# A vision tower on one core: float32r products in the embedding and in both attentions, the attentions in a new order

## The chip, the cores and the metric

The kernel runs on one core of a Trainium2 chip, as one launch. The metric is the device time of that launch in microseconds. The core has five engines that run side by side, each with its own instruction stream: PE (TensorE, matmuls and transposes), DVE (VectorE), ACT (ScalarE), POOL (GpSimd) and SP (SyncE, which here issues the DMA transfers). They meet at semaphores only. An engine takes its instructions in the order in which they are written; one that waits holds up all that stand behind it.

## The reference

128 images of 3 x 224 x 224 in float32 pass through a small vision tower of width 192 with 12 heads of 16. All of it is float32.

1. **Tokens.** An image is read as 196 rows of 768 numbers; a matmul with W_map (768 to 192) and a bias gives 196 tokens. A class token goes in front (197 rows), a position table is added. A layer norm over the whole image (one mean and one variance for 197 x 192 numbers, then weights and biases for each entry) gives x.
2. **Plain attention.** q, k and v come from x by small matmuls for each head. `softmax(q k / 4) v`, over all 197 tokens, is added to the tokens.
3. **Causal attention.** q, k, v = h @ W_qkv; token x sees tokens up to x alone; the result goes through W_out and b_out, is added to h, and a layer norm over the 192 numbers of a token follows.
4. **Soft mixture of 64 slots.** The tokens are normed, logits against 64 slots give two softmaxes (over the tokens and over the slots); each slot's mean token runs through its own two-layer network (192 to 768 to 192); the slots' results are mixed back to the tokens, added, and a last layer norm follows.

## The kernel before, in words

`build` runs five passes one after the other, each over all images: `embed_pass`, `attend_pass` plain (tiles named `a_`), `attend_pass` causal (`c_`), `route_and_experts` (routing, then the slots' networks), `combine_pass`. Between passes everything lies in scratch tensors in HBM.

A pass is a software pipeline. `pipeline` (L117) calls a `step(c)` for every image number c and a few more to drain; in one step an engine works on several images at once, each some steps behind c: `b5 = c - 5` is the image that entered five steps ago. An `Event` is a semaphore that counts what is done; `wait_ge(ev.sem, ev.at(image))` waits until that image has passed. The order of the work is the order in which these lines are written for each engine: nothing else schedules it. Tiles have two places (`parity`) or four (`place`), and an engine that would write a place again waits for its readers.

**Embedding** (L175 to L447). SP loads an image's rows (98 partitions, two halves of 768). PE turns them with twelve transposes (L421) into three PSUM tiles; ACT copies two of these (L304) and DVE one (L354) into `ptT`. A step later PE multiplies `ptT` with `wmap`, twelve float32 matmuls in two accumulations (L399), into `tokp`. DVE adds the position table and sums (L349); a matmul with a constant matrix gives every partition the mean (L428); ACT squares (L310), a second constant matmul sums the squares (L444), ACT takes the root (L321), DVE the reciprocal and the norm (L373, L376, tile `xn`). A step later again PE turns x (L408), ACT copies it (L300, `xT`), PE makes q and k (L434) and v (L438). q and k are split for the attention into three bf16 parts: ACT writes the high one (L172), DVE the remainder from PSUM (L366), POOL the middle and the low one from the remainder (L281, L283).

**Attention** (L450 to L902). In a step, six rounds k = 0 to 5 go over the 12 heads. For image c-2, PE makes query-side scores in bf16 (L764), which DVE only reduces to a maximum for each query and head (L710). For c-3 PE turns the maxima (L830), DVE and POOL split them into three bf16 rows (L715, L717, L600, L602), and SP copies these with three transfers (L556) into the rows under the queries, so that the key-side scores come out with the maximum already taken off. For c-4 PE makes those key-side scores (L794; it waits for the three transfers in front of the first round), ACT takes the exponential (L662) and PE multiplies with the values in three groups of four heads (L809, float32), which ACT copies out (L677, L681). For c-5 PE turns the outputs (L899) and DVE divides by the sums (L737, L739). For c-6 the rows are turned back (L846), ACT copies them (L666, `hT`), and PE projects in float32: in the plain pass q, k (L863) and v (L873) of the next attention, in the causal one the output (L854). In the causal pass a masking matmul in bf16 stands in front of each score matmul: on the query side L761, on the key side L782 and L790. The pipeline is six steps deep.

**Routing** (L905 to L1208) is a pipeline of ten steps with many small instructions. PE issues in each step three matmuls whose result nobody reads (`keep_warm`, L1156), one at the step's head, one ahead of `yp`, one ahead of `lgp`, and 24 of them once at the start.

## Time and profile before

| what | us |
|---|---|
| median of three runs shown (5302.35 to 5529.85) | 5401.76 |
| the profiled execution | 5288.51 |
| its span, first to last instruction | 5286.5 |
| PE busy in the span | 4968.5 (94%) |
| PE weight loads | 4268.8 (81%) |
| DVE busy | 3312.5 (63%) |
| ACT busy | 2771.0 (52%) |
| POOL busy | 1829.6 (35%) |

The profile's mean granted clock of TensorE is 0.959 of full speed. A busy time adds the lengths of instructions, from start to end; matmuls overlap, so PE's time for a row of matmuls is read from start to start. The profile is of one execution; its time and the three runs shown differ by up to 4.6%.

### The profile page before, as it was taken

Reading aid. Unit: us, or ns where it says so; the run is one execution under the profiler, and the core shown is the slowest. Engines: PE = TensorE matmul, PEld = TensorE weight load, DVE = VectorE, ACT = ScalarE, POOL = GpSimd, SP = SyncE. Lnnn points to the kernel's source line nnn. Section 1 sums busy time; section 2 is a strip of 40 time slices with the busy share of each in tenths; the row PEclk is TensorE's granted clock in tenths of the full one; section 3 lists DMA queues with packets and bytes.
Section 4 is the critical chain, followed back from the end, with each engine's and each line's share of the span. In section 5 each row is a group of like instructions: output and inputs, shape, how many; then the busy total and the mean of one; then the engine's idle time right before and its main releaser. Section 6 shows DMA issues by size and latency. Waiting matters only on the chain. (4 is left out here: it accounts for less than half of the span.)

```text
span 5286.5 us, 158284 instructions
## 1 busy us (share of the span) xinstructions
PE 4968.5 (94%) x48885; PEld 4268.8 (81%) x48951; DVE 3312.5 (63%) x9371; ACT 2771.0 (52%) x7044; POOL 1829.6 (35%) x2821
## 2 busy tenths in 40 slices
PE   8999999889999999999997999999999888879988
PEld 7999999867777777777776888888888666669975
DVE  4555555466666666666655666666666578870057
ACT  3444444345555555555553555555555478874445
POOL 2333333323333333333331222222222256651135
PEclk9999999989999999999997999999999899999965
DMA  5777777666766666666755666666666323339977
GB/s 141 174 174 173 175 173 173 160 128 151 152 151 152 151 151 152 151 152 151 151 118 114 133 129 133 129 133 130 132 130 132 76 81 86 88 89 271 276 219 232
DMA packets 701721, 789.04 MB, mean 149 GB/s; under 512 B 362639, under 2 KB 514989, under 8 KB 701646
## 3 DMA queue, kind: packets, MB, share of 16 engines
q1 hardware_dynamic: 701646, 788.10, 64.0%
q8 instruction: 40, 0.66, 0.1%
q14 instruction: 35, 0.29, 0.0%
HBM read 518.50 MB, written 265.72 MB: 148 GB/s over the span
## 5 line engine op out<-in xcount | busy, mean ns | idle before, releaser
L710 DVE TENSOR_REDUCE a_mx<-a_sq 99x2 f32<-99x394 f32 x1536 | 798.6, 562 | 171.5 <-PE a_sq L764 166.0
L710 DVE TENSOR_REDUCE c_mx<-c_sq 99x2 f32<-99x198 f32 (+1 forms) x1536 | 656.6, 462 | 259.5 <-PE c_sq L764 245.3
L662 ACT ACTIVATE a_ex<-a_sk 99x792 f32<-99x792 f32 (+1 forms) x768 | 639.6, 833 | 207.8 <-PE a_sk L794 176.4
L662 ACT ACTIVATE c_ex<-c_sk 99x792 f32<-99x792 f32 (+1 forms) x768 | 511.8, 666 | 331.6 <-PE c_sk L794 227.0
L399 PE MATMUL e_tokp<-e_wmap,e_ptT 128*99 128x192 f32 x3072 | 531.6, 330 | 1.0 <-ACT e_ptT L304 1.0
L399 PEld LDWEIGHTS e_tokp<-e_wmap,e_ptT 128*99 128x99 f32 x3072 | 492.8, 167 | 2.6 <-ACT e_ptT L304 1.3
L764 PE MATMUL a_sq<-a_ks,a_qs 96*99 96x198 bf16 x3072 | 431.9, 255 | 39.3 <-DVE a_vx L694 27.8
L761 PE MATMUL c_sq<-c_maskb,c_identb 99*99 99x198 bf16 x1536 | 381.4, 260 | 41.0 <-DVE c_bout L700 27.4
L794 PE MATMUL a_sk<-a_qs,a_ks 99*99 99x198 bf16 (+1 forms) x3072 | 408.0, 254 | 6.8 <-issue 6.8
L764 PE MATMUL c_sq<-c_ks,c_qs 96*99 96x99 bf16 (+1 forms) x3072 | 413.4, 230 | 0.0
L600 POOL CAST c_mxp<-c_mxr 12x198 bf16<-12x198 f32 x128 | 43.4, 339 | 1027.6 <-DVE c_mxr L717 1027.6
L863 PE MATMUL a_work<-a_hT,a_wqkv 96*96 96x198 f32 x2048 | 390.0, 333 | 4.5 <-DVE a_rest L725 2.5
L281 POOL CAST e_parts<-e_rest 96x396 bf16<-96x396 f32 x256 | 172.8, 675 | 630.6 <-DVE e_rest L366 630.6
L794 PEld LDWEIGHTS a_sk<-a_qs,a_ks 99*99 99x99 bf16 (+1 forms) x3072 | 298.4, 127 | 99.5 <-issue 72.7
L764 PEld LDWEIGHTS a_sq<-a_ks,a_qs 96*99 96x99 bf16 x3072 | 297.9, 127 | 76.4 <-DVE a_mx L710 41.4
L725 DVE SCALAR_TENSOR_TENSOR a_rest<-a_work,a_parts 96x396 f32<-96x396 f32 x256 | 145.1, 567 | 330.6 <-ACT a_parts L172 330.6
L809 PE MATMUL a_pvp<-a_ex,a_vx 99*32 99x198 f32 (+1 forms) x6144 | 341.1, 339 | 0.5 <-issue 0.5
L300 ACT COPY e_xT<-e_xtp 96x396 f32<-96x396 f32 x128 | 62.3, 487 | 522.1 <-PE e_xtp L408 522.1
L863 PEld LDWEIGHTS a_work<-a_hT,a_wqkv 96*96 96x96 f32 x2048 | 316.8, 164 | 15.3 <-DVE a_rest L725 3.8
L764 PEld LDWEIGHTS c_sq<-c_ks,c_qs 96*99 96x99 bf16 x3072 | 325.4, 128 | 0.0
L621 POOL CAST a_parts<-a_rest 96x396 bf16<-96x396 f32 x256 | 131.7, 514 | 531.8 <-DVE a_rest L725 531.8
L809 PE MATMUL c_pvp<-c_ex,c_vx 99*32 99x198 f32 (+1 forms) x6144 | 274.8, 296 | 0.1
(182 smaller groups left out, 11602.3 us busy)
## 6 DMA issues: line engine op xcount, KB each, us to landing
e_patches<-in_x SPq DMA_DIRECT2D x128, 588.0 KB
x_w<-in_fc SPq DMA_DIRECT2D x128, 576.0 KB, 5.8
scr_qk<-e_parts SPq DMA_DIRECT2D x128, 445.5 KB
scr_qk<-a_parts SPq DMA_DIRECT2D x128, 445.5 KB
scr_tv<-e_tv SPq DMA_DIRECT2D x128, 297.0 KB
a_tv<-scr_tv SPq DMA_DIRECT2D x128, 297.0 KB
scr_tv<-a_res SPq DMA_DIRECT2D x128, 297.0 KB
c_tv<-scr_tv SPq DMA_DIRECT2D x128, 297.0 KB
```

The costliest lines, as they stand in the source:

```text
L281: pool.tensor_copy(parts[:, b.place, i, :, place_of(i, 1)], rest[:, u, i]).then_inc(middle.sem, 1)
L300: nc.scalar.copy(xT[0:CH, u], xtv).then_inc(x_copied.sem, 1)
L399: mm = nc.tensor.matmul(tokp[:, t], ptT[:, w, k, t * TT:(t + 1) * TT], wmap[:, k], start=(k == 0), stop=(k == KC - 1))
L621: pool.tensor_copy(parts[:, b.parity, i, :, place_of(i, 1)], rest[:, i]).then_inc(middle.sem, 1)
L662: nc.scalar.activation(to, of, ACT.Exp).then_inc(exped.sem, 1)
L710: nc.vector.reduce_max(mx[:, b2.parity, qt, h:h + 2], sq[f % 2][:, :, 0:width], AX.X).then_inc(maxed.sem, 1)
L725: nc.vector.scalar_tensor_tensor(out=rest[:, i], in0=onT, scalar=SCALES[i], in1=parts[:, b6.parity, i, :, place_of(i, 0)], op0=ALU.mult, o ...
L761: nc.tensor.matmul(bank[:, :, qt * TT:(qt + 1) * TT], identb[:], mask_of(0, 2), start=True, stop=False, skip_group_check=True)
L764: mm = nc.tensor.matmul(bank[:, j, 0:keys], qs[0:STACK, b.place, h + j, qt * TT:(qt + 1) * TT], ks[0:STACK, b.place, h + j, 0:keys], start ...
L794: mm = nc.tensor.matmul(buf[0:rows, a, j * SP:(j + 1) * SP], ks[:, b.place, h, kt * TT:kt * TT + rows], qs[:, b.place, h, :], start=not ca ...
L809: mm = nc.tensor.matmul(to, vx[0:rows, b.place, kt, G * g + j, :], of, start=(kt == 0), stop=(kt == 1), skip_group_check=causal)
L863: mm = nc.tensor.matmul(onT[:, o], wqkv[:, h, i * D + o * CH:i * D + (o + 1) * CH], hT[:, h], start=(h == 0), stop=(h == 1))
```

## The change

In words, by pass:

- **Embedding.** The host hands the images over already turned (128 partitions, six blocks of 198 columns, the first and the last column zero), so PE's twelve transposes and the copies of their results go. Each image is split into two float32r tiles: ACT copies all of it to `image_hi`, and `image_lo` is the image less that, the first four blocks on DVE (the last instruction of its step), the last two on POOL (the first of its step). `wmap` is split once. PE makes three products in place of one, high x low, low x high, high x high: 36 matmuls. `tokp` has two tiles, v its own.
- **Both attentions.** Nine steps deep for six. h is split by POOL into float32r high and low parts, the weights once by DVE, and the projections are three products each. The value products of groups 0 and 1 run together, a step after their exponentials; one copy takes both. The maxima are turned in round 1. In the causal pass the key-side masking matmuls go, and POOL sets the masked exponentials to zero (`affine_select`), once a round. SP's order is new.
- **Routing.** Six unread matmuls a step for three.

The core of the diff:

```diff
@@ embed_pass: SP, POOL, ACT, DVE
                 if c.inside(n):
-                    sp.wait_ge(turned.sem, turned.at(c - 4))
-                    sp.dma_start(patches[:, c.place], A["x"][c.number].rearrange("(t p) i -> p t i", t=2)).then_inc(loaded.of(c), 16)
+                    sp.wait_ge(image_low_v.sem, image_low_v.at(c - 4))
+                    sp.wait_ge(image_low_p.sem, image_low_p.at(c - 4))
+                    sp.dma_start(images[:, c.place], A["x"][c.number]).then_inc(loaded.of(c), 16)
...
+                if c.inside(n):
+                    pool.wait_ge(image_high.sem, image_high.at(c))
+                    pool.wait_ge(embedded.sem, embedded.at(c - 2))
+                    m.hold(pool)
+                    pool.tensor_tensor(image_lo[:, u, SPLIT:KC], images[:, c.place, SPLIT:KC],
+                                       image_hi[:, u, SPLIT:KC].bitcast(F32), ALU.subtract).then_inc(image_low_p.sem, 1)
...
                 if c.inside(n):
-                    for i in range(2):
-                        act.wait_ge(turned.sem, turned.at(c, i + 1))
-                        nc.scalar.copy(ptT[:, u, 2 * i:2 * i + 2, 1:1 + PATCHES], tpp[i][:]).then_inc(turned_a.sem, 1)
+                    act.wait_ge(loaded.of(c), loaded.at(c))
+                    act.wait_ge(embedded.sem, embedded.at(c - 2))
+                    nc.scalar.copy(image_hi[:, u], images[:, c.place]).then_inc(image_high.sem, 1)
...
                     nc.vector.scalar_tensor_tensor(out=xn[:, w], in0=xc[:, w], scalar=st[:, w, 5:6], in1=lnb[:],
                                                    op0=ALU.mult, op1=ALU.add).then_inc(normed.sem, 1)
+                if c.inside(n):
+                    dve.wait_ge(image_high.sem, image_high.at(c))
+                    dve.wait_ge(embedded.sem, embedded.at(c - 2))
+                    nc.vector.tensor_tensor(image_lo[:, u, 0:SPLIT], images[:, c.place, 0:SPLIT],
+                                            image_hi[:, u, 0:SPLIT].bitcast(F32), ALU.subtract).then_inc(image_low_v.sem, 1)
@@ embed_pass: PE (b1 = c - 1)
-                    pe.wait_ge(turned_a.sem, turned_a.at(b1))
-                    pe.wait_ge(turned_v.sem, turned_v.at(b1))
-                    pe.wait_ge(tokens.sem, tokens.at(b1 - 1))
+                    pe.wait_ge(image_low_v.sem, image_low_v.at(b1))
+                    pe.wait_ge(image_low_p.sem, image_low_p.at(b1))
+                    pe.wait_ge(tokens.sem, tokens.at(b1 - 2))
                     for t in range(2):
...
+                        for i, (of, by) in enumerate(((image_hi, wmap_lo), (image_lo, wmap_hi), (image_hi, wmap_hi))):
+                            for k in range(KC):
+                                mm = nc.tensor.matmul(tokp[w][:, t], of[:, w, k, t * TT:(t + 1) * TT], by[:, k],
+                                                      start=(i == 0 and k == 0), stop=(i == 2 and k == KC - 1))
@@ attend_pass: POOL, in round k
+                    pool.wait_ge(exped.sem, exped.at(b4, k + 1))
+                    m.hold(pool)
+                    pool.affine_select(late, late, [[0, G], [1, TT]], ALU.is_ge, 0.0, base=0,
+                                       channel_multiplier=-1).then_inc(masked.sem, 1)
...
+                    if b7.inside(n) and k == 4:
+                        u = b7.parity
+                        pool.wait_ge(h_copied.sem, h_copied.at(b7))
+                        pool.wait_ge(h_used.sem, h_used.at(b7 - 2))
+                        m.hold(pool)
+                        pool.tensor_copy(h_hi[:, u], hT[:, u]).then_inc(h_high.sem, 1)
+                        pool.wait_ge(h_high.sem, h_high.at(b7))
+                        pool.tensor_tensor(h_lo[:, u], hT[:, u], h_hi[:, u].bitcast(F32), ALU.subtract).then_inc(h_low.sem, 1)
@@ attend_pass: PE, in round k, behind the two score groups
+                        if b5.inside(n):
+
+                            pe.wait_ge(v_spread.sem, v_spread.at(b5))
+                            if causal:
+                                pe.wait_ge(masked.sem, masked.at(b5))
+                            else:
+                                pe.wait_ge(exped.sem, exped.at(b5))
+                                pe.wait_ge(finished.sem, finished.at(c - 9))
+                            pe.wait_ge(o_copied.sem, o_copied.at(b5 - 1))
+                            value_products(b5, (0, 1))
+                        if b6.inside(n):
+                            pe.wait_ge(o_normed.sem, o_normed.at(b6, 1))
+                            turn_outputs(b6, 1)
+                    if k == 1:
+                        if b3.inside(n):
+                            pe.wait_ge(maxed.sem, maxed.at(b3))
+                            pe.wait_ge(o_normed.sem, o_normed.at(b6))
...
+                                mm = nc.tensor.transpose(mxT[:, t * TT:(t + 1) * TT], mx[:, b3.parity, t], ident[0:TT, 0:TT])
+                            mm.then_inc(max_turned.sem, 1)
+                        if b5.inside(n):
+                            pe.wait_ge(o_copied.sem, o_copied.at(b5, 1))
+                            value_products(b5, (2,))
...
+                    if k == 2 and b8.inside(n) and not causal:
+                        pe.wait_ge(h_low.sem, h_low.at(b8))
...
+                        rows_from(b8, qT, 0).then_inc(q_done.sem, 1)
...
+                    if k == 4 and b8.inside(n) and not causal:
+                        pe.wait_ge(left.sem, left.at(b8, 1))
+                        tokens_from(b8, vp, 2 * D).then_inc(v_done.sem, 1)
...
+                        pe.wait_ge(o_copied.sem, o_copied.at(b5))
+                        turn_outputs(b5, 0)
@@ the projections (called in rounds 2 to 4; rows_from is alike, with 198 columns)
+            PRODUCTS = ((h_hi, w_lo), (h_lo, w_hi), (h_hi, w_hi))
...
+            def tokens_from(b, to, at):
+
+                for t in range(2):
+                    for p, (of, by) in enumerate(PRODUCTS):
+                        for h in range(2):
+                            mm = nc.tensor.matmul(to[:, t], of[:, b.parity, h, t * TT:(t + 1) * TT], by[:, h, at:at + D],
+                                                  start=(p == 0 and h == 0), stop=(p == 2 and h == 1))
+                return mm
@@ route_pass (three places alike)
-                keep_warm(1)
+                keep_warm(2)
```

POOL does its other work of a step in this order in the new attention: round 1 the addition of the tokens (image c-6), round 2 the spreading of the values and the maxima's middle and low parts (c-3), rounds 3 and 5 the q and k parts (c-8, plain pass), round 4 the split of h (c-7); in the causal pass the round's mask stands ahead of each. DVE turns to the maxima's split at round 2, ahead of that round's two reductions. SP issues in a step: the stores of image c-9, the values of c-1, the tokens of c-4, the maxima's three transfers of c-3, the six query and key transfers of c. As before, PE's first key-side score of image c-4 waits for that image's maxima's transfers.

## Rows read from the trace of the kernel before

**Rows 1.** Busy by stage: stretch, length; PE, PEld, DVE, ACT, POOL (counts); clock; DMA share; GB/s.

```profile
20.00:1045.00 1025.00, 1011.34 (x7936) 999.10 (x7936) 573.10 (x1288) 421.83 (x1282) 390.42 (x512) 0.99 0.69 168
1060.00:2800.00 1740.00, 1677.78 (x16896) 1341.26 (x16896) 1149.99 (x2563) 978.97 (x1664) 660.11 (x1024) 0.98 0.67 146
2815.00:4190.00 1375.00, 1351.92 (x17536) 1144.57 (x17536) 938.67 (x2438) 698.01 (x1280) 302.58 (x512) 0.99 0.61 127
...
5073.00:5286.00 213.00, 179.36 (x507) 134.98 (x505) 163.77 (x704) 118.90 (x256) 122.53 (x127) 0.50 0.80 236
```

**Rows 2.** Timeline, one embedding step, PE: start, length (us), line, operation, tiles, count.

```profile
500.04 4.12 PE L399 MATMUL e_tokp<-e_wmap,e_ptT 128*99 128x192 f32 x24
504.00 0.51 PE L408 MATMUL e_xtp<-e_ident,e_xn 99*96 99x99 f32 x4
...
507.87 0.55 PE L399 MATMUL e_tokp<-e_wmap,e_ptT 128*99 128x192 f32 x2
```

**Rows 3.** Timeline, the same step, the other engines; in brackets idle before, releaser.

```profile
499.90 0.57 DVE L366 SCALAR_TENSOR_TENSOR e_rest<-e_qp,e_parts 96x396 f32<-96x396 f32 x1 [0.89 <-ACT e_parts L172]
...
501.26 0.87 POOL L283 TENSOR_TENSOR e_parts<-e_rest,e_parts 96x396 bf16<-96x396 f32 x1
...
501.52 1.03 DVE L376 SCALAR_TENSOR_TENSOR e_xn<-e_xc,e_st,e_lnb 99x384 f32<-99x384 f32 x1
...
504.54 0.49 ACT L300 COPY e_xT<-e_xtp 96x396 f32<-96x396 f32 x1 [4.06 <-PE e_xtp L408]
...
506.22 0.45 ACT L310 ACTIVATE e_junk<-e_tv,e_st 99x192 f32<-99x192 f32 x1 [0.42 <-DVE e_st L357]
506.22 0.62 DVE L359 SCALAR_TENSOR_TENSOR e_xc<-e_tv,e_st,e_lnw 99x384 f32<-99x384 f32 x1
...
507.12 0.48 ACT L172 ACTIVATE e_parts<-e_qp 96x396 bf16<-96x396 f32 x1
```

**Rows 4.** Groups by line and shape: count | busy us, mean ns | idle, releaser.

```profile
L662 ACT ACTIVATE a_ex<-a_sk 99x792 f32<-99x792 f32 x384 | 320.4, 834 | 109.9 <-PE a_sk L794 109.9
...
L621 POOL CAST a_parts<-a_rest 96x396 bf16<-96x396 f32 x256 | 131.7, 514 | 531.8 <-DVE a_rest L725 531.8
...
L1450 DVE TENSOR_TENSOR o_z<-o_zp,o_h 99x768 f32<-99x768 f32 x64 | 61.3, 958 | 46.7 <-PE o_zp L1481 28.9 <-ACT o_res L1432 17.6
```

**Rows 5.** Timeline, plain attention, PE, a little over one step.

```profile
1899.81 0.34 PE L830 MATMUL a_work<-a_ident,a_mx 99*12 99x99 f32 x2 [0.16 <-DVE a_on L739]
...
1907.28 1.46 PE L873 MATMUL a_pvp<-a_wqkv,a_hT 96*99 96x192 f32 x8
1908.58 0.51 PE L794 MATMUL a_sk<-a_qs,a_ks 99*99 99x198 bf16 x4
1908.93 0.51 PE L764 MATMUL a_sq<-a_ks,a_qs 96*99 96x198 bf16 x4
...
1912.95 0.34 PE L830 MATMUL a_work<-a_ident,a_mx 99*12 99x99 f32 x2 [0.16 <-DVE a_on L739]
```

**Rows 6.** Timeline, causal attention, all engines, a little over one step.

```profile
3499.99 0.48 ACT L666 COPY c_hT<-c_work 96x396 f32<-96x396 f32 x1 [0.21 <-PE c_work L846]
...
3500.16 2.34 SPq L556 DMA_DIRECT2D c_qs<-c_mxp  x3
...
3502.11 0.71 PE L809 MATMUL c_pvp<-c_ex,c_vx 99*32 99x198 f32 x16
...
3502.76 0.37 PE L782 MATMUL c_sk<-c_maskb,c_identb 99*98 99x396 bf16 x1
...
3510.31 0.52 POOL L602 TENSOR_TENSOR c_mxp<-c_mxr,c_mxp 12x198 bf16<-12x198 f32 x1
...
3510.55 0.48 ACT L666 COPY c_hT<-c_work 96x396 f32<-96x396 f32 x1 [0.21 <-PE c_work L846]
```

**Rows 7.** Timeline, routing: a store's issue and the instruction that waits for it.

```profile
4450.90 0.49 SPq L999 DMA_DIRECT2D scr_mix<-r_cT  x1
...
4452.90 0.67 DVE L1092 TENSOR_SCALAR r_h<-r_hp,r_mv,r_st 99x192 f32<-99x192 f32 x2 [0.58 <-DMA scr_mix<-r_cT]
```

More of the change, by code:

```diff
@@ L24 @@
 BF16 = mybir.dt.bfloat16
+F32R = mybir.dt.float32r
 ALU = mybir.AluOpType
@@ L268, in _ @@
         def _(pool):
-            for e in (middle, low):
+            for e in (middle, low, image_low_p):
                 e.seed(pool)
@@ L288, in _ @@
         def _(act):
-            for e in (turned_a, squares, std, x_copied, high):
+            for e in (image_high, squares, std, x_copied, high):
                 e.seed(act)
@@ L588, in _ @@
         def _(pool):
-            for e in (max_mid, max_low, v_spread, added, middle, low):
+            for e in (max_mid, max_low, v_spread, added, masked, h_high, h_low, middle, low):
                 e.seed(pool)
@@ L610, in step @@
-                b = c - 6
-                if b.inside(n) and not causal:
-                    for i in range(2):
-                        pool.wait_ge(left.sem, left.at(b, i + 1))
-                        if i:
-                            pool.wait_ge(low.sem, low.at(b, i))
-                        elif (c - 3).inside(n):
-                            pool.wait_ge(v_spread.sem, v_spread.at(c - 3))
-                        else:
-                            pool.wait_ge(added.sem, added.at(b))
-                        m.hold(pool)
-                        pool.tensor_copy(parts[:, b.parity, i, :, place_of(i, 1)], rest[:, i]).then_inc(middle.sem, 1)
-                        pool.wait_ge(middle.sem, middle.at(b, i + 1))
-                        pool.tensor_tensor(parts[:, b.parity, i, :, place_of(i, 2)], rest[:, i],
-                                           parts[:, b.parity, i, :, place_of(i, 1)], ALU.subtract).then_inc(low.sem, 1)
@@ L642, in _ @@
+            pipeline(pool, n, DEPTH, R, step)
         @block.scalar
@@ L675, in step @@
-                    if b5.inside(n) and k == 0:
-                        act.wait_ge(summed.sem, summed.at(b5, 3))
-                        nc.scalar.copy(ot[:, b5.parity, 2], pv).then_inc(o_copied.sem, 1)
-                    if b4.inside(n) and k in (2, 4):
-                        g = k // 2 - 1
-                        act.wait_ge(summed.sem, summed.at(b4, g + 1))
-                        nc.scalar.copy(ot[:, b4.parity, g], pv).then_inc(o_copied.sem, 1)
-            pipeline(act, n, 6, R, step)
+                    if b8.inside(n) and not causal:
+                        if k in (3, 4):
+                            i = k - 3
+                            done, p = ((q_done, qT), (k_done, kT))[i]
+                            act.wait_ge(stored.of(b8 - 2), stored.at(b8 - 2))
+                            act.wait_ge(done.sem, done.at(b8))
+                            split_high(nc.scalar, parts[:, b8.parity, i, :, place_of(i, 0)], p, SCALES[i]).then_inc(high.sem, 1)
+                        if k == 5:
+                            act.wait_ge(v_done.sem, v_done.at(b8))
+                            nc.scalar.copy(res[:, b8.place, 1], vp).then_inc(finished.sem, 1)
@@ L684, in _ @@
+            pipeline(act, n, DEPTH, R, step)
         @block.vector
@@ L720, in step @@
-                    if b6.inside(n):
-                        if k in (2, 3) and not causal:
-                            i = k - 2
-                            dve.wait_ge(high.sem, high.at(b6, i + 1))
-                            dve.wait_ge(low.sem, low.at(b6 - 1, i + 1))
-                            nc.vector.scalar_tensor_tensor(out=rest[:, i], in0=onT, scalar=SCALES[i],
-                                                           in1=parts[:, b6.parity, i, :, place_of(i, 0)], op0=ALU.mult,
+                    if b8.inside(n):
+                        if k in (3, 4) and not causal:
+                            i = k - 3
+                            dve.wait_ge(high.sem, high.at(b8, i + 1))
+                            dve.wait_ge(low.sem, low.at(b8 - 1, i + 1))
+                            nc.vector.scalar_tensor_tensor(out=rest[:, i], in0=(qT, kT)[i], scalar=SCALES[i],
+                                                           in1=parts[:, b8.parity, i, :, place_of(i, 0)], op0=ALU.mult,
@@ L742, in _ @@
[L742 removed]
+            pipeline(dve, n, DEPTH, R, step)
         @block.tensor
         def _(pe):
[L746 removed]
+            for e in (scored_q, max_turned, scored_k, summed, o_turned, h_turned, projected, q_done, k_done, v_done):
                 e.seed(pe)
```

485 lines of the change are left out of this document (236 added, 249 removed).

## The prediction, made before the changed kernel was run

> **What bounds the kernel now.** I read the busy shares by stage first. One launch runs five stages in turn; in the embedding PE is busy 1011 of 1025 us, in the plain attention 1678 of 1740, in the causal one 1352 of 1375, all near full clock [rows 1]. Then the order of one image on each engine. An embedding step lasts 7.83 us and opens with 24 instructions of the embedding product (a float32 matmul is two) in 3.96 us, 0.165 each [rows 2]. The reader should see that PE never waits there, while DVE's last work of a step, the normalisation, ends 6.4 us after that product: it lies under the next step's product [rows 2, 3]. A plain-attention step is 13.14 us [rows 5], a causal one 10.56 [rows 6]. So less PE work helps as long as no new ring of waits is longer than PE's own work. That is the whole question here.
>
> The sum is made against the profiled execution, 5288.5 us (span 5286.5). It lies 2.1% under the median shown, 5401.8, so the executions differ by as much as the change may.
>
> **Price of a float32r matmul.** No row shows one. Four bf16 matmuls of 198 columns take 0.35 us, 0.0875 each; a float32 instruction of 192 columns takes 0.163 (eight in 1.30) [rows 5]. These are the ends, 0.08 to 0.165. I take 0.085, the bf16 row, because the split into high and low parts makes three single products where float32 had two double instructions.
>
> **Embedding.** Removed: twelve PE transposes an image, the copies of their results. Product: 36 x 0.085 = 3.1 us for 3.96. Added: ACT makes image_hi (1188 elements), DVE image_lo (792), POOL the rest (396). PE's own work falls to about 3.1 + 3.87 - 1.0 = 6.0 us (3.87 is what follows the product now [rows 2]; the twelve go at the float32 price a column, 98 columns). But the order closes a ring. DVE does image_lo of image c as the *last* thing of a step, behind the normalisation of image c-1; that needs the variance, which needs the embedding of c-1; and PE's embedding of c waits for image_lo of c. What was hidden under the next product now stands in front of it. Around the ring, from the end of the product:
> - xT copy starts 0.54 later and lasts 0.49 [rows 2, 3]; ACT then runs image_hi. 792 elements take 0.83 [rows 4] and 396 take 0.49 [rows 3], so 1188 take 1.17: it ends at 2.1.
> - The squares follow; the q split starts 0.90 behind their start and lasts 0.48 [rows 3]: 3.45.
> - DVE from the q remainder to the start of the normalisation 1.62, which lasts 1.03 [rows 3]: 6.1. The two PSUM remainders and the copy of v stand in that 1.62.
> - image_lo, 792 elements: an addition of 768 takes 0.96 [rows 4], the 384 of xc 0.62 [rows 3], which would be 1.25: 1.0 to 1.3 alone.
> - What POOL does to it: the normalisation has the shape of xc and takes 1.03 for 0.62 while POOL subtracts [rows 3]. POOL's two splits will be running again, so 0.1 to 0.7 more. I take 1.4 in all, started 0.1 before the normalisation's end as its neighbours are: 7.4, and 0.1 to PE.
>
> The Trainium skill, SBUF — State Buffer, section "SBUF: two separate sides", has a rule that speaks against this change: the port pair that DVE and GpSimd share is an exclusive lock, and a DVE instruction with two SBUF inputs, as image_lo is, loses to a GpSimd one that began first and waits for all of it. By that image_lo waits out a whole subtraction, 0.87, and the sum would be 5700. The trace agrees as far as it goes: 1.03 for 0.62, less than a whole one.
>
> Step: 3.1 + 7.5 = **10.6 us** (10.2 to 11.2) for 7.83: +2.78 x 128 = **+356 us** (+303 to +431). Loading the image (608 KB for 588) lies a step ahead and is covered.
>
> **Plain attention.** q, k, v: eight float32 instructions each, v in 1.30 [rows 5], q and k 1.34 by columns; now twelve at 0.085 to 0.0875, 1.05, 1.05 and 1.02. That is 0.86 us less. Two groups of value products run behind each other, saving one drain of about 0.2. PE then has about 10.9 us of issue (by columns it issues 11.9 now and waits 1.2; less 1.06). Walking the new step, these waits stay: maxima's transposes behind the normalised rows 0.15, h's transposes behind the maxima's remainder 0.15, v behind the q remainder 0.1, the second query fill behind DVE's last reduction 0.3. So **11.6 us** (11.2 to 12.2) for 13.14: -1.54 x 128 = **-197 us** (-120 to -248). POOL gains h_hi and h_lo, cast and subtraction, 0.51 and 0.87 [rows 3, 4]; it has 6.5 us of work in the step and they are due a step later, so nothing. SP's reordered transfers wait at the step's head for the low parts of image c-9, done 2 us in, then go on: nothing.
>
> **Causal attention.** Removed: the mask matmuls of the key scores (nine) and 0.3 of the projection; PE issue falls by 1.3 us. Added: six masks on POOL, 396 elements each. None is in the trace; a cast of 396 takes 0.51, a subtraction 0.87 [rows 3, 4]. I take 0.6, nearest the cast, as it reads one operand; nothing excludes more. Here another ring is longer than PE's work. The maxima of image c-3 are turned later (k=1 instead of k=0), and POOL splits them behind mask 2, which waits for exp 2. From a step's first key score, by columns: keys and queries 0.35 + 0.36, two value groups at 0.65 [rows 6], output transposes 0.33, keys and queries 0.54, wait and transposes of the maxima 0.5, a value group 0.65, keys 0.35: 4.4. Then exp 0.25 + 0.83, mask 0.6, spreading the values 0.65 with its gap, the maxima's middle and low 0.95 (the low one is 0.52 [rows 6]): 7.7. SP issues three transfers in 2.34 [rows 6], the third 1.6 in, and a transfer lands 2.0 after its issue [rows 7]: 11.3. The next step's first key score waits for it: 11.3 to 11.7, with 0.4 for POOL's waits. I take **11.7** (10.5 to 12.2) for 10.56: +1.14 x 128 = **+146 us** (-8 to +210).
>
> **The rest.** Both attentions run three more steps of filling and draining, most of them short: +20 (10 to 40). Routing: three more unread matmuls an image, 0.22 us each by columns. One stands where PE waits for DVE anyway; two push back the transposes whose copy SP stores, and DVE waits for that store [rows 7]: two steps of ring, +0.1 each: +13 (0 to +80). Changed constants, +3.
>
> **Sum:** 5288 + 356 - 197 + 146 + 20 + 13 + 3 = 5629, say **5630 us**, 4.2% over the median shown and 6.5% over the profiled execution.
>
> **Rivals.**
> - *The clock falls in the embedding's gaps.* PE would work 6.0 of 10.6 us with one gap of about 4. In the last stage, where PE works in short bursts, the granted clock is 0.50, the lower level of 1.2 GHz, throughout [rows 1]. At it the product takes 6.2: +3.1 x 128 = +397 at worst, half of it likelier, 5830. Against it: the gap may be too short. The Trainium skill, TensorE: Matmul & The Clock Gate, HAM oscillation, says that waits between bursts make each burst start slow; the trace's last stage agrees. Chance 0.18.
> - *The causal ring isn't there* (the transfer lands while other work stands in front), and PE's work sets that stage: 10.56 stays or gets a little shorter, and the plain stage reaches 11.3: 5630 - 150 - 40 = 5440. Chance 0.16.
> - *A faster kernel: image_lo comes early enough.* If DVE reached it less than 3.5 us behind the product, before PE finishes q, k and v, PE would set the embedding at 6.0 plus about 0.9 of waits, 6.9: -118 instead of +356, so 5155, and 5010 without the causal ring. For it: PE's sum. Against: DVE's order is fixed in the code, and it waits for the variance. Chance 0.08.
> - *float32r does not run at the single price*, and the change does not cut PE's work at all: 0.08 more for 36 matmuls in the embedding (+365) and in the plain attention (+365), about +60 in the causal one: 6420. Chance 0.06.
>
> **How the numbers follow.** My forecast has 0.52. Two per cent around the median is 5294 to 5510, about what a measurement of this kernel can tell from no change. Faster: the third rival, 0.08. Within: the second, and a little of the forecast's own lower edge, 0.20. Slower: the rest, 0.72. The range: the terms' lower bounds do not all fall together, but the second rival belongs in it, so 5420; above, the clock rival and executions slower than the profiled one, as before, give 5960. That leaves out the fast case, the dear float32r and the worst clock, 0.2.
>
> **What would show it.** Embedding: image_lo directly ahead of each product, PE idle some 4 us a step, 10.6 us between products. Plain: 11.6 us between the maxima's transposes. Causal: PE waiting for the maxima's transfer at the step's first key score. Matmuls of 192 columns 0.085 apart. I am wrong if PE is busy through the embedding step, or if float32r spaces are 0.16.

## The result, and the profile after

The changed kernel takes **6047 us** (median of ten runs, 6041 to 6052); the kernel before 5402 (ten runs, 5289 to 5530). The ratio is **1.137 [1.132, 1.142]**; it is taken against those executions of the kernel before that lie near its profiled one, since in the others its clock was lower (more on that at the routing experiment). The forecast was 5630, slower, with a range up to 5960: the sign is right, the size is not. The profiled execution took 6061.67 us, span 6058.9, which is 772 more than before.

Busy time by stage in the changed kernel, in the columns of [rows 1], with the stages in the same order (routing, which [rows 1] leaves out, is the fourth):

```profile
20.00:1645.00 1625.00, 1127.25 (x7936) 1079.58 (x7936) 628.73 (x1288) 446.15 (x1154) 634.46 (x640) 0.77 0.44 106
1655.00:3245.00 1590.00, 1517.33 (x18432) 1292.67 (x18432) 1154.32 (x2565) 933.48 (x1536) 835.65 (x1280) 0.98 0.78 161
3255.00:4955.00 1700.00, 1515.11 (x16896) 1261.81 (x16896) 931.95 (x2441) 645.83 (x1152) 883.60 (x1536) 0.81 0.48 103
4965.00:5510.00 545.00, 517.01 (x4059) 367.84 (x4122) 454.76 (x2296) 426.31 (x2171) 313.51 (x511) 1.00 0.28 81
5836.00:6058.00 222.00, 181.44 (x512) 136.88 (x512) 164.14 (x704) 118.89 (x256) 123.61 (x128) 0.50 0.79 229
```

The reader should look at the clock first. Before it was 0.98 or more in the three long stages; now it is 0.77 in the embedding and 0.81 in the causal attention, and 0.98 in the plain one. Of TensorE's two levels, 2.4 and 1.2 GHz, PE had the lower one for nearly half of the embedding. From the start of one image's step to the next, averaged over the stage without its first and last five steps, a step takes 12.59 us in the embedding (7.85 before), 11.95 in the plain attention (13.16), 12.88 in the causal one (10.56) and 4.18 in routing (4.14).

One embedding step in the changed kernel, as a timeline (what answers to [rows 2] and [rows 3]):

```profile
704.31 0.88 POOL L294 TENSOR_TENSOR e_parts<-e_rest,e_parts 96x396 bf16<-96x396 f32 x1
704.42 1.19 DVE L386 SCALAR_TENSOR_TENSOR e_xn<-e_xc,e_st,e_lnb 99x384 f32<-99x384 f32 x1
...
705.14 1.73 POOL L292 CAST e_parts<-e_rest 96x396 bf16<-96x396 f32 x1
705.53 0.97 DVE L391 TENSOR_TENSOR e_image_lo<-e_images,e_image_hi 128x792 fp32r<-128x792 f32 x1
...
706.64 1.31 PE L415 MATMUL e_tokp<-e_wmap_lo,e_image_hi 128*99 128x192 f32 x6 [3.54 <-DVE e_image_lo L391]
...
707.74 1.20 PE L415 MATMUL e_tokp<-e_wmap_hi,e_image_lo 128*99 128x192 f32 x6
...
708.74 1.07 PE L415 MATMUL e_tokp<-e_wmap_hi,e_image_hi 128*99 128x192 f32 x6
...
709.66 0.70 PE L415 MATMUL e_tokp<-e_wmap_lo,e_image_hi 128*99 128x192 f32 x6
...
710.73 0.70 PE L415 MATMUL e_tokp<-e_wmap_hi,e_image_hi 128*99 128x192 f32 x6
...
718.47 1.31 PE L415 MATMUL e_tokp<-e_wmap_lo,e_image_hi 128*99 128x192 f32 x6 [3.49 <-DVE e_image_lo L391]
```

The normalisation is followed at once by `image_lo`, and `image_lo` by the product: PE idles 3.54 us ahead of it, as the ring was described. But then the product's six-matmul rows take 1.1, 1.0 and 0.92 us from start to start (0.15 to 0.18 a matmul) and only after that 0.53 (0.09). The first half of the product runs at about half the rate. By groups (instructions | busy us, mean ns of one | idle before):

```profile
L415 PE MATMUL e_tokp<-e_wmap_lo,e_image_hi 128*99 128x192 f32 x1434 | 281.9, 359 | 411.2 <-DVE e_image_lo L391 411.2
...
L436 PE MATMUL e_qp<-e_xT,e_wqkv 97*96 97x198 f32 x476 | 108.0, 349 | 0.5
```

The q matmuls, which come behind the product, are at their old length; 0.35 us was what they took before as well. The stretch ahead of the clock's fall in that step, and the one behind it, in the columns above:

```profile
699.40:706.00 6.60, 3.38 (x28) 2.98 (x26) 4.50 (x10) 3.46 (x9) 3.22 (x4) 1.00 0.23 79
706.20:709.40 3.20, 2.76 (x16) 2.77 (x17) 0.30 (x1) 0.00 (x0) 1.55 (x2) 0.50 0.20 61
```

PE waits from 703.10 to 706.64, and the granted clock goes from 1.00 to 0.50 at 706.1. So the clock falls in the wait, and what stands first behind the wait pays. Between 60 and 1600 us all 123 waits of this kind (3.0 to 3.5 us) have a fall in them.

The plain attention (what answers to [rows 5]), PE alone:

```profile
2401.35 0.41 PE L853 MATMUL a_pvp<-a_h_hi,a_w_lo 96*96 96x198 f32 x2
2401.60 0.35 PE L853 MATMUL a_pvp<-a_h_lo,a_w_hi 96*96 96x198 f32 x2
...
2402.34 0.35 PE L853 MATMUL a_pvp<-a_h_hi,a_w_hi 96*96 96x198 f32 x2
2402.53 0.51 PE L821 MATMUL a_sk<-a_qs,a_ks 99*98 99x198 bf16 x4
...
2411.23 0.33 PE L899 MATMUL a_work<-a_ident,a_mx 99*12 99x99 f32 x2
...
2423.13 0.33 PE L899 MATMUL a_work<-a_ident,a_mx 99*12 99x99 f32 x2
```

Between the maxima's transposes lie 11.90 us. Pairs of float32r matmuls of 198 columns start 0.18 to 0.19 us apart. From the first pair to the second it is 0.25, so that twelve take 1.18; but the first matmul's start stands only 0.03 us behind the one before it, so that part of the 1.18 belongs to the work before.

The causal attention (what answers to [rows 6]), first the key scores of a round at half the rate, then a step at full rate:

```profile
3901.16 0.90 PE L821 MATMUL c_sk<-c_qs,c_ks 99*99 99x198 bf16 x4
```

```profile
3922.22 0.55 PE L821 MATMUL c_sk<-c_qs,c_ks 99*99 99x198 bf16 x4 [1.13 <-DMA c_qs<-c_mxp]
...
3925.59 0.33 PE L899 MATMUL c_work<-c_ident,c_mx 99*12 99x99 f32 x2 [0.26 <-DVE c_on L740]
...
3926.34 0.35 DVE L754 SCALAR_TENSOR_TENSOR c_mxr<-c_work,c_mxp 12x198 f32<-12x198 f32 x1
...
3928.08 0.55 POOL L624 TENSOR_SCALAR_AFFINE_SELECT c_ex<-c_ex 99x396 f32<-99x396 f32 x1 [0.90 <-ACT c_ex L701]
...
3928.58 0.50 POOL L643 COPY c_vx<-c_val 99x384 f32<-99x384 f32 x1
...
3929.45 0.52 POOL L650 TENSOR_TENSOR c_mxp<-c_mxr,c_mxp 12x198 bf16<-12x198 f32 x1
...
3930.00 2.34 SPq L592 DMA_DIRECT2D c_qs<-c_mxp  x3
...
3933.72 0.55 PE L821 MATMUL c_sk<-c_qs,c_ks 99*99 99x198 bf16 x4 [1.15 <-DMA c_qs<-c_mxp]
```

At full rate the ring reads as forecast: from the first key score to the transposes 3.4 us, to the issue of the transfers 7.8, to their landing 11.5, and the next key score waits 1.15 us for them. At 3901 the same four key-score matmuls take 0.90 us where they take 0.55 at 3922. The 47 steps in which all key scores run at full rate take 11.5 us on the mean (11.3 to 11.9), the eleven with all of them at half rate 16.2, the rest lie between. Not every wait brings the clock down: of 88 waits of 1.05 to 1.4 us ahead of a step's first key score, 49 have a fall in them or within 1.5 us behind them. It can last long: behind the wait that ends at 3894 the granted clock is 0.50 up to 3911, though PE never waits in that time.

### The profile page after: what moved, and what is told of

It reads as the page before. It is cut to its first block and busy times, and to the rows that moved or that the text cites. A ratio compares the mean times of both kernels' runs of the same rounds, so it can differ in the third digit from the quotient of the medians.

```text
span 6058.9 us, 163645 instructions
## 1 busy us (share of the span) xinstructions
PE 5166.4 (85%) x50192; PEld 4443.5 (73%) x50260; DVE 3369.5 (56%) x9376; ACT 2694.5 (44%) x6660; POOL 2829.2 (47%) x4229
## 5 line engine op out<-in xcount | busy, mean ns | idle before, releaser
L624 POOL TENSOR_SCALAR_AFFINE_SELECT c_ex<-c_ex 99x396 f32<-99x396 f32 (+1 forms) x768 | 420.4, 548 | 756.0 <-ACT c_ex L701 755.9
L415 PE MATMUL e_tokp<-e_wmap_lo,e_image_hi 128*99 128x192 f32 x1536 | 302.2, 360 | 462.4 <-DVE e_image_lo L391 434.5
L415 PEld LDWEIGHTS e_tokp<-e_wmap_lo,e_image_hi 128*99 128x99 f32 x1536 | 262.5, 267 | 473.0 <-DVE e_image_lo L391 333.8
L284 POOL TENSOR_TENSOR e_image_lo<-e_images,e_image_hi 128x396 fp32r<-128x396 f32 x128 | 131.7, 1029 | 859.7 <-ACT e_image_hi L315 859.7
L362 DVE SCALAR_TENSOR_TENSOR e_tv<-e_tokp,e_posb 99x384 f32<-99x384 f32 x128 | 71.4, 558 | 739.4 <-PE e_tokp L415 739.4
L799 PE MATMUL c_sq<-c_ks,c_qs 96*99 96x99 bf16 (+1 forms) x3072 | 481.5, 257 | 0.0
L799 PEld LDWEIGHTS c_sq<-c_ks,c_qs 96*99 96x99 bf16 x3072 | 386.2, 149 | 0.0
L292 POOL CAST e_parts<-e_rest 96x396 bf16<-96x396 f32 x256 | 283.8, 1109 | 126.9 <-DVE e_rest L376 126.9
L821 PE MATMUL c_sk<-c_qs,c_ks 99*99 99x198 bf16 x1536 | 244.2, 290 | 110.0 <-DMA c_qs<-c_mxp 98.1
L836 PE MATMUL c_pvp<-c_ex,c_vx 99*32 99x198 f32 (+1 forms) x6144 | 320.7, 355 | 5.5 <-issue 3.4
```

Of the source, the lines that this page charges most:

```text
L284: pool.tensor_tensor(image_lo[:, u, SPLIT:KC], images[:, c.place, SPLIT:KC], image_hi[:, u, SPLIT:KC].bitcast(F32), ALU.subtract).then_inc ...
L292: pool.tensor_copy(parts[:, b.place, i, :, place_of(i, 1)], rest[:, u, i]).then_inc(middle.sem, 1)
L362: nc.vector.scalar_tensor_tensor(out=tv[:, b.place, 0], in0=tokp[w][:], scalar=1.0, in1=posb[:], op0=ALU.mult, op1=ALU.add, accum_out=st[: ...
L415: mm = nc.tensor.matmul(tokp[w][:, t], of[:, w, k, t * TT:(t + 1) * TT], by[:, k], start=(i == 0 and k == 0), stop=(i == 2 and k == KC - 1))
L624: pool.affine_select(late, late, [[0, G], [1, TT]], ALU.is_ge, 0.0, base=0, channel_multiplier=-1).then_inc(masked.sem, 1)
L799: mm = nc.tensor.matmul(bank[:, j, 0:keys], qs[0:STACK, b.place, h + j, qt * TT:(qt + 1) * TT], ks[0:STACK, b.place, h + j, 0:keys], start ...
```

## The experiments

A ring is here a chain of waits that leads from one step's work back to the same work in the next, so that a step cannot be shorter than the chain. My theory after the result: both rings are there about as long as forecast, and the clock falls in the waits that they make. The rivals: float32r work itself pulls the clock down; the rings are longer than thought and the clock is a bystander; POOL and DVE hold each other up. Stages run one after the other, so each is read by its own step.

**1. `image_lo` early.** ACT makes `image_hi` at the head of its step, and DVE `image_lo` behind `xc`:

```diff
 # ACT: image_hi ahead of the copy of xT;  DVE:
                 nc.vector.scalar_tensor_tensor(out=xc[:, w], ...)
+                nc.vector.tensor_tensor(image_lo[:, u, 0:SPLIT], ...)
                 ...
                 nc.vector.scalar_tensor_tensor(out=xn[:, w], ...)
-                nc.vector.tensor_tensor(image_lo[:, u, 0:SPLIT], ...)
```

> Against the changed kernel, only the embedding differs: ACT makes image_hi first in its step, ahead of the copy of the transposed rows, and DVE makes image_lo right behind xc instead of last. Theory (the ring over image_lo, and a clock that falls in the gap it makes): the product no longer waits for image_lo, PE works almost throughout, the embedding step falls from 12.59 to 6.9 us (6.5 to 7.5), the stage's granted clock is above 0.97, the other stages stay; the run takes 6060 - 5.7 x 128 = 5330 us. Rival (float32r matmuls are slow or pull the clock down by themselves, whatever the order): PE sets a step of 9.5 us or more and the clock stays under 0.85. Rival (DVE or POOL, working against each other, bound the step): image_lo is still late, 9 to 10 us a step.

Measured: 5356 us; the embedding step 7.15, the other stages as in the changed kernel. Busy times of most of that stage, in the columns above, and then PE's waits there (us in total, times, longest):

```profile
100.00:900.00 800.00, 730.27 (x6943) 694.98 (x6944) 588.46 (x1121) 419.41 (x1009) 471.13 (x560) 1.00 0.73 192
```

```profile
PE e_statp L430 <- DVE e_tv L362: 43.2, 118, 0.4
PE e_qp L436 <- ACT e_xT L315: 28.3, 75, 0.8
```

No wait for `image_lo` is left, and the same float32r matmuls run at the full clock. That float32r pulls the clock down, or that DVE and POOL bound the step at 9 us, falls.

**2. The ring kept, the gap filled.**

```diff
                 if b1.inside(n):
+                    for _ in range(12):
+                        nc.tensor.matmul(unread[:], fill[:, 0:128], fill[:, 128:640], start=True, stop=True)
                     pe.wait_ge(image_low_v.sem, image_low_v.at(b1))
```

> Against the changed kernel, twelve unread bf16 matmuls of 512 columns (2.6 us at the full clock) stand on PE in the embedding ahead of the wait for image_lo, where PE idles 3.5 us a step; the order is the same, the ring stays. Theory (ring of 10.6 us plus a clock that falls in the gap): the granted clock of the stage rises from 0.77 to over 0.95 and the step falls from 12.59 to 10.6 us (10.3 to 11.0); the run takes 6060 - 2.0 x 128 = 5805 us. Rival (the ring is 12.6 us long by DVE, ACT and POOL alone and the clock is a bystander): the clock rises and the step stays at 12.4 to 12.7. Rival (the unread matmuls come in the product's way): over 12.7.

Measured: 5780 us; the embedding step 10.43, clock 1.00. The stage's busy times, and the product and q by groups as above:

```profile
100.00:1300.00 1200.00, 1054.38 (x8396) 837.83 (x8510) 563.40 (x1152) 398.31 (x1035) 572.79 (x576) 1.00 0.50 131
```

```profile
L420 PE MATMUL e_tokp<-e_wmap_lo,e_image_hi 128*99 128x192 f32 x1380 | 170.1, 259 | 94.2 <-DVE e_image_lo L394 94.2
...
L441 PE MATMUL e_qp<-e_xT,e_wqkv 97*96 97x198 f32 x460 | 104.4, 349 | 0.4
```

More work on PE makes the stage 2.16 us a step shorter. The product's matmuls go from 359 to 259 ns, q stays at 349. What is left of the wait, 94.2 us in 115 steps or 0.82 each, brings no fall. This splits the embedding's loss: 10.43 - 7.85 = 2.58 us are the ring, 12.59 - 10.43 = 2.16 the clock.

**3. The same in the causal attention.**

```diff
                         if k == 0:
+                            pe.wait_ge(exped.sem, exped.at(b4 - 1, 5))
+                            for _ in range(16):
+                                nc.tensor.matmul(sk[0][:, 0, 396:512], fill[:, 0:TT], fill[:, 128:244], start=True, stop=True)
                             pe.wait_ge(max_in_place.of(b4), max_in_place.at(b4))
```

They write into the spare end of a score tile, hence the first wait.

> Against the changed kernel, sixteen unread bf16 matmuls of 116 columns (about 0.9 us) stand on PE in the causal attention ahead of the wait for the maxima's transfer, with which a step begins; nothing else moves. Theory (ring of 11.5 us, which the steps at full clock show, plus a clock that falls in that wait): the clock of the stage rises from 0.82 to over 0.95 and the step falls from 12.88 to 11.5 us (11.3 to 11.8); the run takes 6060 - 1.4 x 128 = 5880 us. Rival (the fall comes of something else in the step than this wait, the projection in float32r or the lost mask matmuls): the clock stays near 0.82 and the step at 12.6 to 13.2.

Measured: 5844 us; the causal step 11.33, no key score at half rate any more. The timeline around a step's head, and the stage's busy times:

```profile
3922.24 2.34 SPq L593 DMA_DIRECT2D c_qs<-c_mxp  x3
...
3924.65 0.98 PE L878 MATMUL c_sk<-c_fill 128*99 128x116 bf16 x16
...
3925.76 0.34 PEld L823 LDWEIGHTS c_sk<-c_qs,c_ks 99*99 99x99 bf16 x4 [0.27 <-DMA c_qs<-c_mxp]
```

```profile
3300.00:4650.00 1350.00, 1265.64 (x17619) 1064.13 (x17617) 845.74 (x2264) 595.14 (x1071) 822.75 (x1430) 1.00 0.56 122
```

0.98 us of unread matmuls stand in the wait, and the transfers still land 3.5 us behind their issue. So the ring is 11.33 - 10.56 = 0.77 us of the loss and the clock 12.88 - 11.33 = 1.55. By the changed kernel's own steps at full rate, 11.5, it would be about 1.0 and 1.3.

**4. The causal ring cut.**

```diff
 # POOL, round 2
+                    <split of the maxima: middle and low part>
                     mask(k)
                     <spreading of the values>
-                    <split of the maxima: middle and low part>
```

> Against the changed kernel, POOL in the causal attention splits the maxima ahead of mask 2 and of the spreading of the values, some 2.7 us sooner; in the plain attention it does so ahead of the spreading alone. Theory (the ring over the maxima's transfer): the step's first key score no longer waits for the transfer, PE sets the step, the clock goes back over 0.95 and the causal step falls from 12.88 to 10.4 us (10.1 to 10.9), the plain one stays at 11.9; the run takes 6060 - 2.5 x 128 = 5740 us. Rival (POOL's masks, six of 0.55 us, are the ring, not the transfer): the wait moves to the value products for the masks or to the next image's exponentials, and the step stays over 11.5. Rival (the clock falls without the wait too): the transfer is in time, and the step stays over 12.

Measured: 5783 us; the causal step 10.74, clock 0.99. PE's waits in that stage:

```profile
PE c_pvp L837 <- POOL c_ex L624: 48.8, 116, 0.6
PE c_work L900 <- DVE c_on L741: 31.0, 121, 0.3
PE c_sq L797 <- DVE c_mx L763: 25.4, 120, 0.2
```

The wait for the transfer is gone and with it the clock's fall, with nothing unread added. What the step now waits for longest is the one that the first rival named, POOL's masks, 48.8 us in some 121 steps or 0.40 each, but that is too little to keep it over 11.5. Without it the step would be 10.34, near the 10.4 expected; experiment 6 takes it away.

**5. Both orders together.** The edits of 1 and 4 in one kernel.

> Against the changed kernel: image_hi first on ACT and image_lo behind xc on DVE in the embedding, and POOL's split of the maxima ahead of mask 2 in the causal attention, the two edits that were run alone. Theory (each stage had its own ring, and the clock fell only in their waits): the gains add, embedding step 7.15 us, plain 11.92, causal 10.74, granted clock over 0.98 in all three; 6060 - 5.44 x 128 - 2.14 x 128 = 5090 us (5070 to 5120), under the profiled execution of the kernel before (5288) by some 4%. Rival (a stage's clock or its transfers depend on what the stage before did): one of the steps is off by over 0.2 us, and the sum with it.

Measured: 5145 us (5142 to 5152), 2.7% under the profiled execution of the kernel before (5289), but 55 us over what was expected. The plain and the causal step are 12.00 and 10.74; the embedding step is 7.52 for 7.15, at a clock of 0.96. From one step's q to the next, nine of its 127 steps take 10.0 us, the others 7.3. Such a step as a timeline:

```profile
241.19 1.18 ACT L311 CAST e_image_hi<-e_images 128x1188 fp32r<-128x1188 f32 x1 [3.33 <-DMA e_images<-in_x]
...
242.28 0.48 ACT L315 COPY e_xT<-e_xtp 96x396 f32<-96x396 f32 x1
...
242.88 0.91 PE L436 MATMUL e_qp<-e_xT,e_wqkv 97*96 97x198 f32 x4 [0.92 <-ACT e_xT L315]
...
243.63 1.30 PE L436 MATMUL e_kp<-e_xT,e_wqkv 97*96 97x198 f32 x4
...
244.72 1.53 PE L441 MATMUL e_vp<-e_wqkv,e_xT 97*99 97x96 f32 x8
...
246.63 1.29 PE L415 MATMUL e_tokp<-e_wmap_lo,e_image_hi 128*99 128x192 f32 x6
...
250.71 0.70 PE L415 MATMUL e_tokp<-e_wmap_hi,e_image_lo 128*99 128x192 f32 x6
```

ACT's `image_hi`, now in front, waits 3.33 us for the image's transfer and holds the copy of the transposed rows up behind it; PE waits 0.92 us for the copy, just behind its usual 0.42 for the mean. The granted clock falls 1 us later: k takes 1.30 us for the usual 0.83, v 1.53 for 0.86, and half of the product runs slow, so that the step is 2.7 us longer than the others. Most such waits cost nothing more: of the stage's 52 waits of 0.5 to 1.33 us for the copy, ten have a fall within 1.9 us behind them (0.76 to 1.33 us long), 42 have none (up to 1.03 us). In the run alone (1.) no step behind the first five was over 7.7 us, and PE's waits for that copy came to 28.3 us in the stage for 45.8 here: a margin that one execution keeps and another doesn't.

**6. Masks by group.** The value products of the first two groups wait for four masks, not six:

```diff
-                                pe.wait_ge(masked.sem, masked.at(b5))
+                                pe.wait_ge(masked.sem, masked.at(b5, 4))
                             value_products(b5, (0, 1))
 ...
+                                pe.wait_ge(masked.sem, masked.at(b5))
                             value_products(b5, (2,))
```

> As the run with both orders, and in the causal attention the first two groups of value products wait for four of POOL's six masks instead of all six; the third group waits for the rest. Theory (with the maxima in time, PE's longest wait of a step is the one for POOL's masks, 0.40 us of 10.74 by its trace): that wait goes, the causal step is 10.35 us (10.25 to 10.55), the total 5040 us (5015 to 5075). Rival (POOL works 6.9 us of the 10.7, but the last mask is late because exp 6 is late; the third group's wait takes the place of the first's): the step stays at 10.6 to 10.75.

Measured: 5078 us (5070 to 5088). The causal step is 10.25, under the 10.56 of the kernel before, and PE waits for no mask; the rival falls. The sum was missed by the embedding's steps of 10 us again (ten of them).

**7. The routing's part alone.** The kernel before with `keep_warm(2)` for `keep_warm(1)` in the three places.

> The kernel before with six unread matmuls an image in routing instead of three, the one small part of the change by itself. Theory (they stand beside PE's waits, and push two transposes back by 0.1 us at most): the routing step is 4.18 us for 4.14, the total 5 us more in the profiled execution, no difference by its times, and the spread of the kernel before, 5289 to 5530 us from run to run, stays. Rival (that spread comes from a clock that falls in the routing in some executions, and the unread matmuls hold it): the runs lie within 1% of one another near 5295 us, 1.5 to 2.5% under the median of the kernel before.

Measured: 5298 us (5294 to 5312, six runs); the routing step 4.18, the profiled execution 5300, 12 us over that of before. Routing itself, from its first instruction to the first of the slots' networks, takes 562.3 us for 555.7; the other 5 us lie in stages that the edit doesn't touch. So the part costs some 7 us, as this theory said (+5), and half of the prediction's 13. But the runs also lie within 0.4% of one another, while the kernel before, in the same comparison, had 5292 to 5529 at a mean granted clock of 0.958 down to 0.894: the rival's forecast of the times. That the clock falls in routing there was not seen.

**8. `image_lo` early on DVE alone.** As 6, but ACT keeps the changed kernel's order.

> As the run with the masks by group, but ACT keeps the changed kernel's order (the copy of the transposed rows, then image_hi); of the embedding only DVE's order is other, image_lo behind xc. In the runs with image_hi first, some 18 of 127 embedding steps took 10 us: image_hi waited for the image's transfer, held the copy of the transposed rows up behind it, PE waited up to 1.4 us for that, and the next product ran at half the clock. Theory (image_hi in front of the copy is the fault): image_hi ends 2.1 us behind the product, image_lo at 3.6, near PE's end of v; every step is 7.0 us (6.8 to 7.3), clock over 0.99, the whole 5078 - 0.5 x 128 = 5015 us (4995 to 5035). Rival (image_lo comes 0.5 us later than PE wants it, and the wait for it takes the place of the one for the copy): steps of 7.4 to 7.6, or the clock falls in it, and the whole stays at 5060 to 5100 or goes over.

Measured: 5066 us (5063 to 5071), 0.955 [0.952, 0.957] of the kernel before. The steps of 10 us are gone (7.37 to 7.57, clock 1.00; there were nine and ten of 127 in the two runs, not eighteen in each). But the step is 7.44: the rival's number, by an engine that neither side had named.

```profile
609.07 0.98 DVE L374 TENSOR_TENSOR e_image_lo<-e_images,e_image_hi 128x792 fp32r<-128x792 f32 x1
609.24 1.69 POOL L284 TENSOR_TENSOR e_image_lo<-e_images,e_image_hi 128x396 fp32r<-128x396 f32 x1 [2.30 <-ACT e_image_hi L315]
...
611.17 0.77 PE L415 MATMUL e_tokp<-e_wmap_lo,e_image_hi 128*99 128x192 f32 x6 [0.54 <-POOL e_image_lo L284]
```

POOL's third of `image_lo` takes 1.69 us beside DVE's part, which began 0.17 us sooner, and PE waits for it.

**9. The kernel before with nothing unread in routing.** `keep_warm(0)` in the three places.

> The kernel before without the three unread matmuls an image in routing. Theory (in the executions of the kernel before that took up to 5529 us, the clock fell in routing, which six unread matmuls prevent and three do not always): the routing's granted clock is 0.5 to 0.6 throughout, its step 5.9 us or more for 4.14, and the whole about 5290 + 1.85 x 128 = 5530 us. Rival (the spread has its place in another stage): the routing keeps its clock over 0.9 or its step under 4.6 us, and the whole is 5250 to 5350.

Measured: 5446 us. The routing stage, in the columns above:

```profile
4300.00:4850.00 550.00, 490.89 (x2674) 423.42 (x2674) 354.15 (x1850) 373.16 (x1749) 249.27 (x412) 0.50 0.23 66
```

The clock is 0.50 throughout, the step 5.38 us, not 5.9: 1.24 x 128 = 159 us. So an execution in which routing loses its clock throughout would take about 5450. Whether that is what happened in the longer executions of the kernel before stays open: there is no profile of one, and some took 5530.

**10. All of `image_lo` on DVE.** As 8, with `SPLIT = KC`; POOL's subtraction and the waits for it go.

> As the run with image_lo behind xc on DVE alone moved, but DVE makes all six slices of image_lo (1188 elements) and POOL none. In that run POOL's third of image_lo, 396 elements, took 1.69 us while DVE's part ran beside it (1.02 elsewhere), and PE waited up to 0.6 us a step for it. Theory (POOL's part is late because the two engines hold each other up): DVE alone takes 1.43 us (792 take 0.97), ends 0.4 us before POOL did, PE waits for no image_lo; the embedding step falls from 7.44 to 7.05 us (6.9 to 7.2), the whole from 5066 to 5016 us (5000 to 5035). Rival (DVE's chain to the variance and the normalisation is what sets the step, and 0.45 us more on it shows): the step stays at 7.4 or grows to 7.9, the whole 5065 to 5125.

Measured: **4998 us** (4994 to 4998), 0.941 [0.933, 0.949] of the kernel before: the embedding step 6.94, plain 11.92, causal 10.25. DVE in that stage, and all that PE waits for there:

```profile
605.77 1.40 DVE L366 TENSOR_TENSOR e_image_lo<-e_images,e_image_hi 128x1188 fp32r<-128x1188 f32 x1
```

```profile
PE e_statp L421 <- DVE e_tv L354: 42.3, 115, 0.4
```

1188 elements take 1.40 us, 792 took 0.97: DVE goes by its elements. The change's parts were worth having: the orders of `image_lo` and of the maxima's split had made it slower than the kernel before, and the wait for all six masks and the division of `image_lo` each cost about 0.5 us of a step more.

## Why the prediction was wrong

The terms of the sum beside what was measured. "Ring" is what the runs with filled gaps (2 and 3) leave, times 128; "clock" is what they give back:

| term | predicted | ring or work | clock |
|---|---|---|---|
| embedding | +356 | +331 | +276 |
| plain attention | -197 | -156 | 0 |
| causal attention | +146 | +99 | +199 |
| fill, routing, constants | +36 | +23 (the remainder) | |
| sum | +341 | +297 | +475 |

- **The step that failed is the clock.** The forecast priced every step of the rings at the full clock, and so put the clock's term at nothing; it came to 475 us. For the embedding the fall stood among the rivals, at a chance of 0.18, with "the gap may be too short" against it and "half of it likelier" of +397: 0.70 of that came. For the causal stage it wasn't there at all, although the same text forecast a wait on PE in every step of it. The sum of the two, 475 us, lies between 5585, which the full clock would have given, and the result. The evidence at hand was the combining stage's 0.50 [rows 1], a stage with PE at work in short bursts; I took it to need that. Here it fell behind about half of the causal stage's waits of 1.05 to 1.4 us, and in experiment 5 behind some of 0.76 us and more. That 5585 lies so near the forecast's 5630 is in part luck: the rings were put 72 us too dear together, the plain attention 41 too cheap.
- The Trainium skill, TensorE: Matmul & The Clock Gate, has in the section "A second HAM failure mode: psum-queue depth-cycling" that PE idling briefly but often between groups of matmuls makes the clock swing too. The causal stage agrees: 0.81, with no wait put down to the transfer over 1.2 us from 3400 to 4700. I had weighed only the section before it, on long waits.
- **The rings were right.** Embedding: 10.6 forecast, 10.43 measured in experiment 2. There, counted from the product's end, `image_hi` ends at 2.1 (2.1 forecast), the normalisation at 6.2 (6.1), and `image_lo` at 7.1 (7.4); the product takes 3.3 (3.1). `image_lo` alone was asked to be 1.4 us with POOL's share in it and took 0.97, and the normalisation before it 1.08 on the mean (1.03 taken). Causal: 11.3 to 11.7 forecast, 11.5 in the changed kernel at full rate, 11.33 with the gap filled; the mask, taken at 0.6, is 0.55. The image's load, called 608 KB for 588, is 594 KB in the unit of the 588; it was covered, as forecast, though no longer once `image_hi` stood in front (experiments 1 and 5).
- **Who holds whom up was wrong for `image_lo`.** POOL's cast of 396 elements beside it took 1.73 us (0.51 elsewhere [rows 4]), `image_lo` 0.97, no more than its elements ask by experiment 10. The Trainium skill, SBUF — State Buffer, section "SBUF: two separate sides", gives the shared port pair for a whole instruction to whichever of the two engines began first. The normalisation agrees: it began 0.11 us behind POOL's subtraction and took 1.19 us for the 0.62 of `xc` [rows 3], though waiting for all that was left of the subtraction, 0.77, would have made 1.39. For `image_lo` the prediction had drawn the wrong side from the rule: the cast's record begins 0.39 us ahead of `image_lo`, and yet the cast was held up; the normalisation was still running when it began, so that the trace doesn't show whose turn it was. In the sum it made no difference, as nobody waits for POOL's splits; in experiment 8 the same thing set the step.
- **Plain attention** missed its 11.6 by 0.35: q, k and v take 1.18, 1.19 and 1.15 from first start to the next work's, for the 1.05, 1.05 and 1.02 that were taken. The price of a float32r matmul, 0.085, is 0.089 (192 columns) to 0.094 (198) in a row; that is about 0.2 of the 0.35. Where the rest lies stays open.
- **Routing** was put too dear (+7 in its stage for +13), and the six unread matmuls also steady the kernel before, which the text didn't weigh.

## What to carry to other kernels

When an edit makes PE wait in every step, even for a microsecond, price the step at both clock levels before adding it up (a short wait may cost nothing, or half the rate for a step and more), and look at the granted clock of the stage before anything else in the new profile. If the wait can't go, fill it with unread matmuls: in experiment 2, 2.5 us of them a step took 2.16 us off. When a product gets a new operand, put the work that makes it behind the last thing that it needs, not at the end of its engine's step, and watch that it stands in front of nobody's transfer.

## What the runs showed of the hardware

- PE at work for 89% of the causal stage (1515 of 1700 us, half-rate stretches included) and still at a granted clock of 0.81; with 0.98 us of unread matmuls a step, or with the wait cut, 1.00 over most of the stage.
- Falls of the granted clock against PE's waits: 123 of 123 waits of 3.0 to 3.5 us in the changed kernel's embedding, 49 of 88 of 1.05 to 1.4 us in its causal stage, 10 of 52 of 0.5 to 1.33 us in experiment 5's embedding, and none of 121 of 0.7 to 0.93 us in experiment 2's.
- A float32r matmul of 192 columns costs 0.089 us at the full clock, about what a bf16 one of 198 columns does (0.0875), and 0.15 to 0.18 at half of it.
- `affine_select` on POOL, 396 float32 elements on 99 partitions: 0.55 us in all of its 768 instructions (0.538 to 0.556).
- POOL's subtraction of 396 elements is 1.02 us alone and 1.69 beside DVE's of 792, whose 0.97 doesn't change.
